# Second attention layer: softmax reciprocals widened by GpSimd and turned by one transpose, output bias by a product of 128 rows

## The diff under test

A new tile, wide, holds for two units the four reciprocals of each query, each repeated 32 times. GpSimd fills it with one broadcast copy for each unit, after the reciprocal is done and after the pair that used this buffer before has been weighed. TensorE then waits for the copy and turns the 128x128 block by one transpose, in place of four products. The copies are ordered with the layer norm's power in GpSimd's queue, position by position, and those of the last round run ahead of and between the network's steps. The tiles bo and ones of the bias product get 128 rows, not 64; the rows added are zero in bo.

```diff
--- before.py
+++ after.py
@@ -994,8 +994,8 @@
 
         wo = sb("wo", [P, 2, KT, D], F32R)
         xr = sb("xr", [P, TT, D])
-        bo = sb("bo", [P // 2, 2, D], F32R)
-        ones = sb("ones", [P // 2, P], F32R)
+        bo = sb("bo", [P, 2, D], F32R)
+        ones = sb("ones", [P, P], F32R)
         enc = sb("enc", [P, TT, D])
         encp = sb("encp", [P, 2, KT, S], F32R)
         cx = sb("cx", [P, KT, S])
@@ -1034,6 +1034,7 @@
         esum = sb("esum", [P, NU, G])
         inverse = sb("inverse", [P, NU, G])
         t = sb("t", [P, 2, G, S])
+        wide = sb("wide", [P, 2, G, DH])
 
         consts_in = sig("consts_in", 1, 16)
         outs_in = sig("outs_in", 1, 16)
@@ -1072,6 +1073,7 @@
         pt_done = sig("pt_done", NU * TT)
         pv_done = sig("pv_done", NU // 2)
         inverse_done = sig("inverse_done", NU)
+        wide_done = sig("wide_done", NU)
         cx_done = sig("cx_done", NU // 2)
         cx_high = sig("cx_high", 2)
         cx_low = sig("cx_low", 2)
@@ -1335,8 +1337,26 @@
             first["stored"](pool, TAIL - 1)
             nc.gpsimd.memset(bo[:].bitcast(F32), 0.0).then_inc(bias_set.sem, 1)
             nc.gpsimd.memset(ones[:].bitcast(F32), 1.0).then_inc(bias_set.sem, 1)
-            for v in range(LAST + 1):
-                rsqrt(v + 2)
+
+            def widen(v, u):
+                if not there(v):
+                    return
+                pool.wait_ge(inverse_done.sem, inverse_done.at(v, u + 1))
+                before = units_before(2, v, u)
+                if before:
+                    pool.wait_ge(pv_done.sem, pv_done.at(before[0], before[1] // 2 + 1))
+                nc.gpsimd.tensor_copy(wide[:, u % 2], inverse[:, u, :].unsqueeze(2).broadcast_to([P, G, DH])).then_inc(wide_done.sem, 1)
+
+            def position(v, p):
+                if p == 1:
+                    rsqrt(v + 2)
+                widen(*unit_at(v, p + 1))
+
+            widen(0, 0)
+            for v in range(END):
+                for p in range(NU):
+                    position(v, p)
+            second["gpsimd"] = position
 
         @block.tensor
         def _(pe):
@@ -1457,11 +1477,8 @@
                                              start=(k == 0), stop=(k == TT - 1), tile_position=(0, j * DH))
                 for x in range(2):
                     u = 2 * pair + x
-                    pe.wait_ge(inverse_done.sem, inverse_done.at(v, u + 1))
-                    for j in range(G):
-                        mm = nc.tensor.matmul(at[j * DH:(j + 1) * DH, (2 + x) * P:(3 + x) * P],
-                                              inverse[:, u, j:j + 1].broadcast_to([P, DH]), ident[:],
-                                              start=True, stop=True, tile_position=(0, j * DH))
+                    pe.wait_ge(wide_done.sem, wide_done.at(v, u + 1))
+                    mm = nc.tensor.transpose(at[:, (2 + x) * P:(3 + x) * P], wide[:, x].rearrange("p g d -> p (g d)"), ident[:])
                 mm.then_inc(pv_done.sem, 1)
 
             def position(v, p):
@@ -2052,15 +2069,22 @@
 
         @block.gpsimd
         def _(pool):
+            ahead = second["gpsimd"]
+            for p in range(4):
+                ahead(END, p)
             pool.wait_ge(consts_in.sem, 16 * 5)
             nc.gpsimd.memset(half[:], -0.5)
             nc.gpsimd.drain()
+            ahead(END, 4)
 
             def steps(b, first=False):
 
                 pool.wait_ge(var_done.sem, var_done.at(b, 1))
                 nc.gpsimd.tensor_tensor(rstd[:], vare[:], half[:].broadcast_to([P, TT]), ALU.pow).then_inc(rstd_done.sem, 1)
 
+                if first:
+                    for p in range(5, POSITIONS):
+                        ahead(END, p)
                 pool.wait_ge(xn_done.sem, xn_done.at(b, 1))
                 if not first:
                     pool.wait_ge(x_out.sem, x_out.at(b - 1, 1))
```

## What the kernel has to compute

```python
def attention(q, k, v, mask):
    scores = jnp.einsum('bhqd,bhkd->bhqk', q, k) / jnp.sqrt(jnp.float32(HD))
    scores = scores * mask - 10000.0 * (1.0 - mask)
    probs = jax.nn.softmax(scores, axis=-1)
    return jnp.einsum('bhqk,bhkd->bhqd', probs, v)
ln_out = layernorm(hidden_states, ln1_s, ln1_b)
q, k, v = jnp.split(ln_out @ w_qkv + b_qkv, 3, axis=-1)
x = hidden_states + merge_heads(attention(..., ltor_mask)) @ w_ao + b_ao
ln_out = layernorm(x, ln2_s, ln2_b)
...
x = x + merge_heads(attention(q, k, v, cross_mask)) @ w_co + b_co
```

## Baseline

| | before |
|---|---|
| median of 3 runs (range) | 1847.55 us (1846.65 to 1848.02) |
| profiled execution: own time, span | 1848.91 us, 1847.1 us |
| busy over the span: TensorE, VectorE, ScalarE, GpSimd | 1727.9, 1203.1, 1062.6, 99.5 us |
| busy from 520 to 1440 us (920 us): TensorE, weight load, VectorE, ScalarE, GpSimd | 869.57, 680.18, 680.05, 665.85, 17.46 us |
| granted clock from 520 to 1440 us, share of full speed | 0.97 |
| chain that ended last | TensorE 81%, VectorE 9%, ScalarE 5% |
| products with the reciprocals (line 1462) | first at 784.4 us, last at 1458.3 us |
| waits from 784 to 1459 us: ScalarE's exponential for VectorE's maxima | 119.0 us |
| the same, VectorE's mask product for scores of TensorE | 82.9 us |
| the same, TensorE's projections for VectorE's encoder parts (line 1718) | 13.6 us |
| the same, TensorE's scores for VectorE's mask product (line 1760) | 9.5 us |

### Profiler output for the unedited kernel

One profiled execution on the slowest core, in us unless ns is written; L12 is line 12 of the kernel. 1 busy time (PEld: TensorE's weight loads), 2 busy tenths in 40 slices (PEclk: granted clock), 3 DMA queues, 4 the chain that ended last, 5 costly groups with the idle time before them and its releaser, 6 DMA issues.

```text
span 1847.1 us, 34084 instructions
## 1 busy us (share of the span) xinstructions
PE 1727.9 (94%) x12736; PEld 1239.9 (67%) x12736; DVE 1203.1 (65%) x2792; ACT 1062.6 (58%) x2333; POOL 99.5 (5%) x79
## 2 busy tenths in 40 slices
PE   4879999999999988999999999999999889999999
PEld 2324343443434334788888788888888779999998
DVE  5666776767676552588878887888878753333332
ACT  2345666756666564687888777877777631111111
POOL 2110101101000000000000000000000000000000
PEclk7779999999999898999999999999999999999999
DMA  6322223223222222666557756666666340000000
GB/s 161 114 85 64 93 86 101 72 88 94 76 70 74 73 61 87 170 150 172 150 154 194 196 169 189 174 174 167 174 170 163 106 134 23 24 24 27 27 26 15
DMA packets 169485, 201.72 MB, mean 109 GB/s; under 512 B 25957, under 2 KB 117221, under 8 KB 169321
## 3 DMA queue, kind: packets, MB, share of 16 engines
q1 hardware_dynamic: 169032, 199.14, 38.4%
q10 hardware_dynamic: 288, 0.39, 0.1%
HBM read 131.84 MB, written 67.63 MB: 108 GB/s over the span
## 4 chain that ended last, share of the span: by engine, by line
PE 81%; DVE 9%; ACT 5%; issue 2%; DMA 1%; DVEq 1%; ACTq 0%; POOL 0%; SPq 0%
PE c_d L2097 10%; PE c_sums L2112 9%; PE b_d L1359 9%; PE b_d L1371 9%; PE a_d L499 6%; PE b_d L1438 5%; PE a_escore L472 5%; PE a_d L569 3%; PE a_d L577 3%; PE a_mscore L484 3%; PE b_score L1426 3%; PE a_d L553 3%; PE b_d L1455 3%; DVE a_mx L802 2%; PE a_d L561 2%
## 5 line engine op out<-in xcount | busy, mean ns | idle before, releaser
L802 DVE TENSOR_REDUCE a_mx<-a_mscore 128x2 f32<-128x1024 f32 x247 | 302.2, 1224 | 171.5 <-PE a_mscore L484 170.3
L639 ACT ACTIVATE a_pt<-a_escore 128x1024 f32<-128x1024 f32 x256 | 262.6, 1026 | 164.9 <-PE a_escore L472 164.7
L1588 ACT ACTIVATE b_pr<-b_t,b_nmax 128x256 f32<-128x256 f32 x512 | 254.4, 501 | 124.3 <-DVE b_nmax L1764 124.3
L1760 DVE TENSOR_TENSOR b_t<-b_score,b_mask 128x1024 f32<-128x1024 f32 x128 | 155.1, 1212 | 85.9 <-PE b_score L1426 85.5
L2196 ACT ACTIVATE c_gT<-c_d,c_b 128x256 f32<-128x256 f32 x128 | 53.9, 473 | 266.1 <-PE c_d L2097 266.0
L1764 DVE CUSTOM_DVE_ANT_0 b_t<-b_t,b_minus 128x256 f32<-128x256 f32 x512 | 187.3, 421 | 16.9
L472 PEld LDWEIGHTS a_escore<-a_qst,a_kst 50*128 50x128 f32 x512 | 50.0, 191 | 180.3 <-ACT a_pt L639 110.4
L472 PE MATMUL a_escore<-a_qst,a_kst 50*128 50x512 f32 x512 | 133.9, 519 | 24.1 <-ACT a_pt L639 23.4
L2241 DVE CAST c_g_high<-c_gT 128x512 fp32r<-128x512 f32 x64 | 40.2, 628 | 171.0 <-ACT c_gT L2196 171.0
L2097 PE MATMUL c_d<-c_ln_high,c_w_high 128*128 128x256 f32 x512 | 144.7, 283 | 2.3 <-DVE c_ln_low L2243 2.3
L2097 PE MATMUL c_d<-c_ln_high,c_w_low 128*128 128x256 f32 x512 | 144.9, 283 | 0.0
(11 more groups left out here) (165 smaller groups left out, 3233.1 us busy)
## 6 DMA issues: line engine op xcount, KB each, us to landing
b_qst<-b_q SPq DMA_DIRECT2D x96, 256.0 KB, 4.8
b_kst<-b_k SPq DMA_DIRECT2D x96, 256.0 KB, 6.4
b_q<-b_qparts SPq DMA_DIRECT2D x64, 256.0 KB, 5.1
b_k<-b_kparts SPq DMA_DIRECT2D x64, 256.0 KB, 3.6
a_qst<-a_q_parts SPq DMA_DIRECT2D x192, 64.0 KB, 2.2
a_kst<-a_k_parts SPq DMA_DIRECT2D x186, 64.0 KB, 2.2
a_k_parts<-a_kparts SPq DMA_DIRECT2D x32, 256.0 KB, 2.3
a_q_parts<-a_qparts SPq DMA_DIRECT2D x32, 256.0 KB, 2.3
```

The lines of the kernel that those rows point to most:

```text
L639: nc.scalar.activation(pt[:, at % RING, :, :], escore[:], ACT.Exp, scale=SCALE).then_inc(exp_done.sem, 1)
L802: nc.vector.tensor_reduce(mx[:, 2 * pair:2 * pair + 2, q], maxima_bank(b, n)[:], AX_X, ALU.max).then_inc(max_done.sem, 1)
L1588: last = nc.scalar.activation(pr[:, u % 2, j, :], t[:, u % 2, j, :], ACT.Exp, scale=-1.0, bias=nmax[:, u, j:j + 1], accum_out=esum[:, u, j ...
```

## Measured

Change in run time: -0.33%.

| | before | after |
|---|---|---|
| median (range), 6 runs each | 1847.78 us (1846.34 to 1849.29) | 1841.71 us (1840.48 to 1842.60) |
| profiled execution: own time, span | 1848.91, 1847.1 us | 1842.27, 1840.5 us |
| TensorE busy, of the span | 1727.9 us | 1717.6 us |
| GpSimd busy, of the span | 99.5 us | 142.4 us |
| VectorE busy, 784 to 1460 us | 558.48 us | 567.51 us |

The ratio is 0.9967, 95% interval 0.9954 to 0.9979: 0.33% faster, a third of the 18 us that were forecast.

The account below looks back on a forecast made before the run. TensorE was taken to bound the second layer, with VectorE second. Savings of 15, 6 and 3 us made 24 us; with a quarter let go, 18 us remained, giving 1829.5 us, range 1822 to 1840 us.

Parts of the forecast that it names:

- TensorE's work would shrink by 24 us: Second layer, TensorE: cheaper reciprocal spreading, bias products and changes of shape together save 24 us.
- for a pair: Reciprocals of each pair: two full-width transposes replace eight 32-column products, saving 0.23 us, times 64 pairs, 15 us.
- at each bias product: Bias product: 128 rows in place of 64 take 0.25 us, not 0.43 us; 0.18 us times 32, 6 us.
- at a change of shape: Eight transposes ahead of the 64-row bias product: 0.80 us, not 0.97 us; 0.17 us times 16, 3 us.
- the new change of shape behind the weighing: TensorE, right behind each pair's weighing: a cost put at 0.12 us, within 0.32 us for the new way.
- GpSimd's copies would be hidden: GpSimd: 128 copies of some 0.4 us each, with buffers free about 10 us early; no new wait should end last.
- a quarter of the gain would go to VectorE: Layer norm, k and q positions: VectorE runs without a gap, TensorE waits; a quarter goes there, leaving 18 us.
- the strongest rival: GpSimd's writes slow VectorE or copies arrive late: 0.5 us at each of 64 pairs, 1858 us; slower given 0.05.

## Review

### Why it was only a third of the forecast

The kernel became faster, 1841.71 us for 1847.78 us (ratio 0.9967), where 1829.5 us with a range from 1822 to 1840 us was forecast. The direction was right, the size was not.

The main cause: TensorE did get 25 us less to do, and 5 to 7 us of that were lost because its granted clock fell from 2.4 to 1.2 GHz behind a wait of 2.06 us in the cross-attention rounds. In every second one of them the 24 products behind the wait took 4.44 us and not 2.94 us; such rounds lasted 45.2 us, against 44.6 us before and 43.6 us where the clock stayed. With 16 needless transposes put into that wait in 8 rounds, the clock stayed, and the kernel took 1834.32 us, 7.4 us less. In the profiled executions the five steady cross rounds in the middle of the layer, which do the same work, took 218.0 us with the filler and 223.0 us without; another 1.5 us lie in the last three rounds of the layer (96.6 and 98.1 us), mostly behind the last filler, and 2.3 us ahead of the layer's first output projection, where the two kernels do the same. So 5 us are shown round by round, and 7.4 us is the difference of the medians. The same kind of filler in the kernel before, whose steady rounds had no fall, brought nothing (1849.88 us). With the wait made 0.6 us shorter by an exchange of two steps of VectorE, the falls in these rounds were gone too and the kernel took 1830.47 us, 11.2 us less, of which 8 x 0.6 = 4.8 us are the shorter wait itself. By a rule in the Trainium skill, "TensorE: Matmul & The Clock Gate", section "HAM oscillation — how this bites in real kernels", waits between groups of matmuls put the engine back to its slow clock, and the group behind each wait starts slow; here the trace agrees in part, with 4.44 us for the group behind the wait in one round and 2.94 us behind the same wait in the next.

Point by point:

- That TensorE's work would shrink by 24 us held: 0.25 us for a pair (forecast 0.23), 0.21 us at each bias product (forecast 0.18; the product itself gave only 0.12 us, and the twelve products behind it 0.09 us that were not forecast), 0.17 us at a change of shape (as forecast). The 0.12 us that the forecast put on the new change of shape behind the weighing came from no row; it measured 0.11 us (the weighing took 1.01 us and not 0.90 us). 64 x 0.25 + 32 x 0.21 + 16 x 0.17 = 25.4 us. The Trainium skill says in "TensorEngine Tiling (Array Packing)", section "Key Properties", that a change of the tiling mode drains the engine; the trace fits this, with 0.97 us for eight transposes ahead of a 64-row product and 0.80 us ahead of one of 128 rows.
- That GpSimd's copies would be hidden held in the steady rounds: a copy took 0.29 us in the median (estimated 0.4; the longest 1.34 us), TensorE never waited for one, and with the copies alone added the rounds stayed at 41.78 and 44.62 us. That kernel was 6 us slower nevertheless, 1854.43 us, nearly all of it (5.8 us) in the last three rounds at a lower granted clock, where VectorE's instructions were no longer than before. What the copies cost at the end of the changed kernel was not measured apart.
- The step that failed is the last one, that a quarter of the gain would go to VectorE and three quarters arrive. It priced the waits at full clock only. The granted clock behind TensorE's waits had no term and cost 5 to 7 us, though the kernel before, read round by round, already has falls to 0.95 to 0.97 in a few rounds of this layer: in one of them the 24 products behind a wait of 1.89 us took 4.47 us. Another 6.3 us, not taken apart, went at the ends of the layer and in its rounds with weight loads.
- The waits at full clock that can be counted come to 5.6 us (3.3 and 2.3 us), about the 6 us that the forecast let go, but the larger part is behind ScalarE, which the forecast did not name. In ten of the 16 rounds the first bias product now comes 0.28 to 0.45 us later than TensorE could start it, behind ScalarE's value copy, which by these rows still reads its PSUM bank. With the first round, and less the few such delays of the kernel before, that is 3.3 us; in four rounds the product follows at once. This shows in the changed kernel's timelines of ScalarE and TensorE:

```profile
1227.57 0.57 ACT L1584 ACTIVATE b_val<-b_d 128x512 f32<-128x512 f32 x1
```

```profile
1227.76 0.44 PE L1481 MATMUL b_d<-b_ident,b_wide 128*128 128x128 f32 x2
1228.24 0.47 PE L1388 MATMUL b_d<-b_bo,b_ones 128*128 128x512 f32 x1
```

  In another round the trace names the value copy as what ended the wait:

```profile
1184.57 0.47 PE L1388 MATMUL b_d<-b_bo,b_ones 128*128 128x512 f32 x1 [0.20 <-ACT b_val L1584]
```

  The value copy of the first rows ends at 1228.14 and the bias product starts at 1228.24; the transposes need 0.19 to 0.20 us, and 0.48 us go by. In the kernel before, in the same place, the copy had ended 0.3 us ahead of the product, which came later.
- In the 8 rounds in which TensorE waits for encoder parts, the idle time behind the reciprocals grew from 1.96 to 2.31 us (start to start, less the group itself) in six, by 0.24 us in one and not at all in one, 2.3 us in all. Of the 0.35 us, 0.25 us come because the saved work lies between the scores that VectorE waits for and the bank that VectorE must free, and 0.1 us because a copy of GpSimd runs beside VectorE's work just there:

```profile
1195.59 0.42 DVE L1781 CUSTOM_DVE_ANT_0 b_t<-b_t,b_minus 128x256 f32<-128x256 f32 x1
...
1195.88 0.29 POOL L1348 COPY b_wide<-b_inverse 128x128 f32<-128x128 f32 x1 [8.53 <-PE b_d L1481]
...
1195.93 0.52 DVE L1781 CUSTOM_DVE_ANT_0 b_t<-b_t,b_minus 128x256 f32<-128x256 f32 x1
```

- Within a round this adds up. TensorE's saving is 4 x 0.25 + 2 x 0.21 + 0.17 = 1.59 us a round; a self-attention round should gain 1.59 - 0.28 = 1.31 us, and gained 1.1 to 1.3 us; a cross-attention round 1.59 - 0.28 - 0.35 = 0.96 us, and gained 0.94 us at full clock. The whole: 25.4 - 3.3 - 2.3 - 7.4 = 12.4 us, of which 6.1 us arrived. The other 6.3 us lie at the two ends of the layer and in the three rounds that also load weights, where TensorE waits for VectorE more often and the clock falls in other places: ahead of the first bias product nothing was gained, the three rounds with weight loads gained 1.8 us together, and the last three took 98.1 us after 98.0 us. This rest was not taken apart.
- The price of the strongest rival was summed wrong: 0.5 us at each of 64 pairs is 32 us, which on top of the forecast of 1829.5 us gives 1861.5 us and not 1858 us. Nothing of that kind happened; TensorE waited for no copy.

What stays open is why the clock falls in one round and not in the next with the same wait. With the transposes alone, TensorE also waited 2.06 us in rounds of 44.22 us, and no steady round had a fall; in the kernel before, a fall followed a wait of 1.89 us in one round and none followed the same wait in the steady rounds. With the transposes alone the kernel took 1841.11 us, the same as with the whole change. The bias part brought 4.9 us alone (1842.92 us) and nothing on top of the transposes.

### What to carry to other kernels

In this kernel TensorE had work nearly all the time and one wait of about 2 us in a round, and with less work the clock fell behind that wait more often, so two savings (6.7 and 4.9 us alone) brought 6.1 us together. In a kernel of this kind, read the granted clock round by round, and not as one mean. Shorten the wait itself first (here two steps of another engine, exchanged, made the changed kernel 11 us faster), or fill it. When a saved stretch lies between the release of another engine and the wait for it, the saving comes back as a longer wait.

### What the runs showed of the hardware

- At the lower clock 24 products of 256 columns had 1.5 us more (4.44 for 2.94 us), and TensorE's busy time grew with it, 43.07 for 41.57 us in a round: a busy engine was not a faster one.
- In the steady cross rounds a wait of 2.06 us was followed by the fall in every second round of the changed kernel (43.6 and 45.2 us by turns), and in none with the transposes alone (44.2 us); one of 1.46 us in none. One of 1.89 us was followed by it in no steady round before, in one of five with the bias product alone (4.60 us for the 24 products behind it), and in one earlier round before (4.47 us).
- A 64-row product between products of 128 rows took 0.43 us, and its neighbours took longer by 0.17 us (0.97 for 0.80 us ahead of it) and 0.09 us (2.85 for 2.76 us behind it); with 128 rows it took 0.31 us.
- A VectorE instruction on 128x256 lasted 0.52 us beside a GpSimd copy of 0.29 us, and 0.42 us alone. The Trainium skill says in "SBUF — State Buffer", section "SBUF: two separate sides", that the port pair VectorE and GpSimd share is an exclusive lock and that the loser fully blocks; here the added time was 0.10 us, though 0.24 us of the copy were left when VectorE's instruction began. The other way round, with the copies added to the kernel before, a copy that began 0.05 us behind VectorE's instruction (1246.84 and 1246.79 us) lasted 0.53 us, and VectorE's stayed at 0.42 us.
